# Second group's scores ahead of block 2, x by ScalarE's queue, unread products at once, finer loads of the last group

## What was changed

At the start x and the small biases are loaded by ScalarE's queue, ahead of all else there; `down_raw` is loaded later, behind the second group's rows; the product of the biases moves behind the projections, and three products of a zeroed, unread tile are issued at once. For the second group (m == 1) the scores of its first sequence come ahead of block 2 instead of behind it, those of its second sequence are issued in two halves with one of them in `y_bank`, the denominators go to `up_banks[0]`, VectorE's `k_totals` moves forward, and block 2's gating moves behind the first masks; the filler products `den`, `between` and one of `up` go. For the last group the first piece of expert weights is loaded in the finer way, the second piece is issued two slots earlier and waits for no block of this group, and the last routed block's product with the weights moves from GpSimd to VectorE. The diff, cut to its core (declarations of the new semaphores left out):

```diff
...
 EARLY_COLS, LATE_COLS = slice(0, 128 * EARLY_BLOCKS), slice(128 * EARLY_BLOCKS, 128 * BLOCKS)
-WARM = {"x1": 6, "x1T": 2, "up": 1, "weight": 4, "den": 3, "between": 2}
+WARM = {"x1": 6, "x1T": 2, "up": 1, "weight": 4}
...
         neg_half = sb("neg_half", [128, TILES])
+        unread = sb("unread", [128, 384])
...
         def score_bank(m, i):
-            return (mid_banks + up_banks + [y_bank] + mid_banks)[i] if m == 0 else ([o_bank, work_bank] + mid_banks)[i % QUADS]
+            if m == 0:
+                return (mid_banks + up_banks + [y_bank] + mid_banks)[i]
+            first = y_bank if m == 1 and i == QUADS else o_bank
+            return ([first, work_bank] + mid_banks)[i % QUADS]
+        def den_bank(m):
+            return up_banks[0] if m == 1 else work_bank
...
         def loads_of(p, groups):
-            return 32 * (groups - 1 if p == 0 and groups > 0 else groups)
+            return 32 * (min(groups, GROUPS - 1) - 1 if p == 0 and groups > 0 else groups)
...
             if g == 0 and n in (1, 2, 3):
-                return ((), (0,), (1, 2))[n - 1]
+                return (0, 1, 2) if n == 3 else ()
...
             sp.dma_start(attn_w[:, :], attn_w_d).then_inc(w_attn_loaded, 16)
-            sp.dma_start(attn_cols[:, :], attn_cols_d).then_inc(w_attn_loaded, 16)
...
                 m, f = g + 1, g + 2
-                if front and n == 5:
+                if front and f > 0 and n == 5:
...
                     load_rows(f)
+                    if f == 1:
+                        sp.wait_ge(up_loaded, 16)
+                        sp.sem_inc(apart, 1)
+                        sp.dma_start(down_raw, down_d).then_inc(down_loaded, 16)
...
                     sp.dma_start(up_raw, up_d[:, BLOCKS * 128:2 * BLOCKS * 128]).then_inc(up_loaded, 16)
-                    sp.dma_start(down_raw, down_d).then_inc(down_loaded, 16)
...
                 if mid and n == 16:
-                    if m == 0:
-                        load_first()
+                    if m in (0, GROUPS - 1):
+                        load_first(m, 1 - u)
...
                         load_wide(0, m, 1 - u)
-                if ffn and n == 2:
+                if ffn and n == (2 if g < GROUPS - 1 else 0):
...
                              ).then_inc(x_tok_loaded, 16)
-            def load_first():
-                sp.wait_ge(weight_written, 16)
+            def load_first(g, u):
+                sp.wait_ge(weight_written, 16 * (g + 1))
                 sp.sem_inc(apart, 1)
-                sp.wait_ge(gate_split, 3)
+                if g == 0:
+                    sp.wait_ge(gate_split, 3)
+                else:
+                    sp.wait_ge(hidden_done, ROUTED * g - PIECE)
                 sp.sem_inc(apart, 1)
-                src = weight_d[0].rearrange("(b e) t -> e b t", e=2)
+                src = weight_d[u].rearrange("(b e) t -> e b t", e=2)
...
                     sp.sem_inc(apart, 1)
-                sp.wait_ge(hidden_done, reached(ROUTED * g + (1 if p == 1 else PIECE * (p - 1))))
+                sp.wait_ge(hidden_done, reached(ROUTED * g + (1 if p == 1 and g < GROUPS - 1 else PIECE * (p - 1))))
...
                 return nc.tensor.matmul(out, lhsT, rhs, start=start, stop=stop, **k)
-            pe.wait_ge(w_attn_loaded, 32)
-            pe.wait_ge(setup_chain, 1)
-            mm(mid_banks[0][:, 0:DIM], bv_wide[:, :], woT).then_inc(bias_mm, 1)
+            pe.wait_ge(setup_chain, 2)
+            for _ in range(3):
+                mm(y_bank[:, 0:256], unread[:, 0:128], unread[:, 128:384])
+            pe.wait_ge(w_attn_loaded, 16)
...
                     pe.wait_ge(x1_lo_done, reached(g + 1))
+                if g == 0 and n == 3:
+                    pe.wait_ge(den_copied, 2)
...
                     pe.wait_ge(down_split, 2)
+                    pe.wait_ge(probs_done, SEQS * QUADS + QUADS + 1)
...
                                 last.then_inc(scores_ready, 1)
+            def first_scores(f):
+                if f == 0:
+                    pe.wait_ge(bias_done, 1)
+                    pe.wait_ge(first_masked, 1)
+                else:
+                    pe.wait_ge(kv_copied, SEQS * (f + 1))
+                    pe.wait_ge(weightT_copied, f)
+                    pe.wait_ge(k_scanned, SEQS * (f + 1))
+                pe.wait_ge(k_exp, reached(f + 1))
+                pe.wait_ge(q_masked, reached(f + 1))
+                scores(f, 0, range(QUADS))
+                if f == 0:
+                    scores(f, 1, (0, 1))
...
                     if m > 0:
-                        pe.wait_ge(probs_done, SEQS * QUADS * m + QUADS + 1)
+                        pe.wait_ge(probs_done, SEQS * QUADS * m + (1 if m == 1 else QUADS + 1))
...
                     down(BLOCKS - LAG, g - 1)
-                if ffn and g == 0 and n in (1, 2):
+                if ffn and g == 0 and n == 1:
...
                     pe.wait_ge(qk_sum_done, reached(m + 1))
-                    if m == 1:
-                        keep_warm(WARM["den"])
...
                         pe.wait_ge(kv_copied, SEQS)
+                    elif m == 1:
+                        pe.wait_ge(gated_done, 2)
...
                     for i in range(TILES):
-                        last = mm(work_bank[2 * HEADS * i:2 * HEADS * (i + 1), 0:128],
+                        last = mm(den_bank(m)[2 * HEADS * i:2 * HEADS * (i + 1), 0:128],
...
                         scores(m, 1, (2, 3))
+                    elif m == 1:
+                        for half in range(2):
+                            pe.wait_ge(probs_done, SEQS * QUADS + 2 * (half + 1))
+                            scores(m, 1, (2 * half, 2 * half + 1))
...
                 if mid and n == 2:
-                    if m == 1:
-                        keep_warm(WARM["between"])
...
                         turn_exponentials(m)
+                if g == -2 and n == 11:
+                    pe.wait_ge(setup_chain, 3)
+                    mm(mid_banks[0][:, 0:DIM], bv_wide[:, :], woT).then_inc(bias_mm, 1)
...
                     last.then_inc(weight_turned, 1)
-                if front and n == 16:
-                    if f == 0:
-                        pe.wait_ge(bias_done, 1)
-                        pe.wait_ge(first_masked, 1)
-                    else:
-                        pe.wait_ge(kv_copied, SEQS * (f + 1))
-                        pe.wait_ge(weightT_copied, f)
-                        pe.wait_ge(k_scanned, SEQS * (f + 1))
-                    pe.wait_ge(k_exp, reached(f + 1))
-                    pe.wait_ge(q_masked, reached(f + 1))
-                    scores(f, 0, range(QUADS))
-                    if f == 0:
-                        scores(f, 1, (0, 1))
+                if front and n == 16 and f != 1:
+                    first_scores(f)
+                if m == 0 and mid and n == 16:
+                    first_scores(1)
...
         def _(act):
-            act.wait_ge(w_attn_loaded, 32)
-            act.wait_ge(setup_chain, 2)
+            nc.scalar.dma_start(xT[:, :], xT_d[:, 0:GROUP]).then_inc(xT_loaded, 16)
+            nc.scalar.dma_start(attn_cols[:, :], attn_cols_d).then_inc(cols_loaded, 16)
+            act.wait_ge(setup_chain, 1)
             nc.scalar.activation(rstd1[:, :], neg_half[:, :], ACT.Exp)
+            act.wait_ge(cols_loaded, 16)
...
                     act.wait_ge(gated_done, reached(BLOCKS * g + n + 1))
+                elif g == GROUPS - 1 and block_at(n, g) == ROUTED:
+                    act.wait_ge(last_hidden_done, 1)
...
                     act.wait_ge(inv_done, reached(m))
-                    nc.scalar.activation(den_cols[:, :], work_bank[:, 0:128], ACT.Copy).then_inc(den_copied, 1)
+                    nc.scalar.activation(den_cols[:, :], den_bank(m)[:, 0:128], ACT.Copy).then_inc(den_copied, 1)
...
                 if g == 0 and n == 6:
+                    act.wait_ge(w_attn_loaded, 16)
...
             V = nc.vector
-            dve.wait_ge(w_attn_loaded, 32)
+            V.memset(neg_half[:, :], -0.5).then_inc(setup_chain, 1)
+            V.memset(unread[:, :], 0.0).then_inc(setup_chain, 1)
+            dve.wait_ge(cols_loaded, 16)
             V.tensor_copy(bv_wide[:, :], attn_cols[:, 2:3].to_broadcast([128, 128])).then_inc(setup_chain, 1)
-            V.memset(neg_half[:, :], -0.5).then_inc(setup_chain, 1)
             dve.sem_inc(resid2_done, 1)
-            dve.wait_ge(const_loaded, 48)
-            dve.wait_ge(bias_mm, 1)
-            V.tensor_tensor(row_bias[:, :], mid_banks[0][:, 0:DIM], row_bias[:, :], ALU.add
-                            ).then_inc(bias_done, 1)
+            def rows_bias():
+                dve.wait_ge(const_loaded, 48)
+                dve.wait_ge(bias_mm, 1)
+                V.tensor_tensor(row_bias[:, :], mid_banks[0][:, 0:DIM], row_bias[:, :], ALU.add
+                                ).then_inc(bias_done, 1)
...
                                          ).then_inc(k_scanned, 1)
+            def gating(n, g):
```

(31 more changed lines are left out.)

## The program it belongs to

```python
def attention(x):                       # 16 heads of 8
    q, k, v = exp(x @ Wq.T + bq), exp(x @ Wk.T + bk), x @ Wv.T + bv
    kv = cumsum(k[:, :, :, None] * v[:, :, None, :], axis=1)
    k1 = cumsum(k, axis=1)
    out = einsum('zsD,zsDd->zsd', q, kv) / sum(q * k1, -1, keepdims=True)
    return out @ Wo.T + bo
def ffn(x):                             # 32 experts of 64, a shared one of 128
    s = sigmoid(x @ gate_w.T)           # top 2 of 4 groups, then top 8 experts, by s + gate_bias
    w = 2.5 * s[top8] / sum(s[top8])
    g, u = einsum('th,eih->eti', x, expert_gate), einsum('th,eih->eti', x, expert_up)
    return sum(w * (silu(g) * u @ down.T)) + shared_mlp(x)
x = layernorm(x + attention(x))
x = layernorm(x + ffn(x))
```

## Where the time went without the edit

| | us |
|---|---|
| median of 3 runs | 457.8 (457.75 to 458.01) |
| profiled execution: its time | 457.99 |
| profiled execution: its span | 456.2 |
| PE busy | 425.7 (93%) |
| DVE busy | 345.7 (76%) |
| POOL busy | 290.6 (64%) |
| ACT busy | 275.8 (60%) |

### Profiler output for the unedited kernel

How to read it: one execution, slowest core, us unless ns; L and a number is a source line. 1 busy time by engine, 2 the same in 40 slices (tenths; PEclk the granted TensorE clock), 3 DMA queues, 4 the chain that set the end, 5 groups by cost and what they waited for, 6 DMA issues and landing times.

```text
span 456.2 us, 10923 instructions
## 1 busy us (share of the span) xinstructions
PE 425.7 (93%) x4004; PEld 327.3 (72%) x4004; DVE 345.7 (76%) x912; ACT 275.8 (60%) x536; POOL 290.6 (64%) x217
## 2 busy tenths in 40 slices
PE   5888999999999999999999999999999999798992
PEld 3656787768776887868777787868877787476771
DVE  2648777896979877896968967796968968767653
ACT  3746357763696448763696448863697347445642
POOL 2555368745797368754797377755687467666781
PEclk9999999999999999999999999999999999999997
DMA  7500664145454453245463453245452443348300
GB/s 238 210 1 7 174 129 88 34 94 132 96 124 91 102 117 96 49 94 118 93 138 84 100 128 85 57 99 116 93 139 51 104 102 86 61 100 183 94 24 23
DMA packets 28677, 45.10 MB, mean 99 GB/s; under 512 B 2000, under 2 KB 10320, under 8 KB 28240
## 3 DMA queue, kind: packets, MB, share of 16 engines
q1 hardware_dynamic: 28624, 44.40, 40.9%
HBM read 41.77 MB, written 2.62 MB: 97 GB/s over the span
## 4 chain that ended last, share of the span: by engine, by line
PE 31%; DVE 29%; issue 13%; POOL 11%; ACT 5%; DMA 2%; DVEq 1%; ACTq 0%; SPq 0%; POOLq 0%
PE bank L345 30%; DVE units L955 7%; POOL units L1057 6%; DVE stats L801 2%; DVE hidden_lo L781 2%; DVE top_of_group L842 2%; POOL rstd L1076 2%; DVE bank L835 2%; POOL xT_lo L1083 2%; DVE x L813 2%; DMA weight_wide<-weight_d 1%; ACT v_pair L718 1%; ACT hidden_hi L637 1%; DVE replaced L874 1%; DVE out_sb L967 1%
## 5 line engine op out<-in xcount | busy, mean ns | idle before, releaser
L1057 POOL TENSOR_TENSOR units<-units,weight_wide 128x512 f32<-128x512 f32 x128 | 177.4, 1391 | 115.6 <-DVE units L955 106.7
L656 ACT ACTIVATE units<-bank 128x512 f32<-128x512 f32 x136 | 80.7, 594 | 74.0 <-PE bank L345 73.8
L781 DVE TENSOR_TENSOR hidden_lo<-units,hidden_hi 128x512 fp32r<-128x512 f32 x112 | 99.7, 892 | 23.3 <-ACT hidden_hi L637 23.3
L637 ACT ACTIVATE hidden_hi<-units 128x512 fp32r<-128x512 f32 x136 | 86.0, 633 | 51.1 <-POOL units L1057 49.4
L955 DVE TENSOR_TENSOR units<-bank,units 128x512 f32<-128x512 f32 x136 | 93.1, 685 | 29.8 <-PE bank L345 22.7
L345 PE MATMUL bank<-x_hi,gate_hi 128*128 128x512 f32 x136 | 62.1, 456 | 5.1 <-DVE units L955 4.8
L345 PE MATMUL bank<-x_hi,up_hi 128*128 128x512 f32 x136 | 54.5, 401 | 2.9 <-ACT units L656 2.9
L345 PE MATMUL bank<-hidden_hi,down_hi 128*128 128x512 f32 x136 | 54.9, 404 | 2.5 <-DVE hidden_lo L781 1.3
L345 PE MATMUL bank<-x_lo,gate_hi 128*128 128x512 f32 x136 | 54.1, 397 | 0.0
L345 PE MATMUL bank<-x_hi,gate_lo 128*128 128x512 f32 x136 | 53.9, 396 | 0.0
L345 PE MATMUL bank<-x_hi,up_lo 128*128 128x512 f32 x136 | 53.9, 396 | 0.0
(11 more groups left out here) (125 smaller groups left out, 689.2 us busy)
## 6 DMA issues: line engine op xcount, KB each, us to landing
weight_wide<-weight_d SPq DMA_DIRECT2D x62, 512.0 KB, 6.6
xT<-xT_in SPq DMA_DIRECT2D x8, 256.0 KB, 6.7
x_tok<-x_in SPq DMA_DIRECT2D x8, 256.0 KB, 7.0
out_dram<-out_sb SPq DMA_DIRECT2D x7, 256.0 KB, 2.3
weight_wide<-up_in SPq DMA_DIRECT2D x1, 1088.0 KB, 8.5
up_raw<-up_in SPq DMA_DIRECT2D x1, 1088.0 KB, 10.6
down_raw<-down_in SPq DMA_DIRECT2D x1, 1088.0 KB, 12.8
weight_d<-weightT SPq DMA_DIRECT2D x8, 64.0 KB, 1.6
```

The lines of the kernel that those rows point to most:

```text
L637: nc.scalar.activation(hidden_hi[place(n, g)][:, :], units[place(n, g)][:, :], ACT.Copy).then_inc(hidden_hi_done, 1)
L656: nc.scalar.activation(units[place(n, g)][:, :], up_banks[2 * n % 3][:, :], ACT.Silu).then_inc(silu_done, 1)
L781: V.tensor_tensor(hidden_lo[place(n, g)][:, :], units[place(n, g)][:, :], hidden_hi[place(n, g)][:, :].bitcast(F32), ALU.subtract).then_in ...
L1057: G.tensor_tensor(units[place(n, g)][:, :], units[place(n, g)][:, :], weight_wide[:, w % (2 * PIECE), :], ALU.mult).then_inc(hidden_done, 1)
```

## On the chip

| | before | after |
|---|---|---|
| median of 4 runs (us) | 457.9 (457.75 to 458.41) | 451.56 (450.13 to 451.63) |
| profiled execution: time, span | 457.99, 456.2 | 451.50, 449.7 |
| PE busy | 425.7 | 424.5 |

A forecast was written before the change was run, and what follows sets the result against it. The steady groups were taken as bound by TensorE (busy 93% of the span) and unchanged, so gains elsewhere pass to the end. Start 1.7 + second group 2.6 + last group 1.7 = 6.0 us off 457.8: 451.8 us, range 448.8 to 455.2.

The forecast's parts named there:

- first step: Start: x issued first on ScalarE's queue comes 1.0 us earlier, a possibly faster clock gives 0.7 us; 1.7 us in all.
- the second group's: Second group: scores ahead of block 2's products, second ones by halves; up to 1.9 and 1.25 us go, counted 2.6 us.
- the last group's: Last group: finer, earlier expert weight loads give TensorE back more than 1.15 but under 2.83 us; counted 1.7 us.
- the weight transposition: Second group: it and its copy still stand ahead of the scores, so only 2.6 us is counted.
- the way to the other side: Around 45 to 56 us: without fillers TensorE's clock falls, 5 us more, start gains nothing, about 460 us; slower 0.07.
- a clock that rises or not: Start: unread products may or may not raise TensorE's clock for the passes over x; 0.7 of 1.9 us counted.

## Afterwards

### Why the prediction was right in its total and wrong in its first step

The forecast was 451.8 us (448.8 to 455.2), the measured time 451.56 us. The total was right. Of its three terms the second group's was of the right kind and 0.7 us too small, the last group's was right to 0.1 us, and the start's was wrong.

**The main cause of the gain is the second group's order.** The forecast said 2.6 us: the scores no longer stand behind block 2's products, and the second masks no longer wait for TensorE. The traces show 3.26 us. From the copy of the turned expert weights to block 3's products the kernel took 10.64 us and now takes 7.38 us: the scores start 1.88 us sooner after the copy, the second masks 1.09 us sooner after the scores, the rest 0.29 us sooner after the masks. With this part alone put back, the stage took 10.66 us and the kernel 454.73 us. TensorE's busy share would not have shown it: of the 3.26 us only 0.77 us were its waiting, and 2.49 us its busy time, for the most part filler products that had held the room which block 2's products now take. The forecast held back too much for the weight transposition, which stays ahead of the scores but leaves only 0.68 us between copy and scores.

**Not the removal of the fillers.** The old kernel with only the fillers removed took 460.99 us against 458.46 us. In the old order TensorE was then busy for 1.48 of the 4 us up to 50 us, and its granted clock was 0.50 (1.2 GHz) from there to 56.5 us. This is the way to the other side that the forecast named (a fall of the clock between 45 and 56 us), and it is real. In the changed kernel it did not come: block 2's products lie in the gap, TensorE is busy for all of 45 to 50 us, and the clock reads 1.00. The forecast's number for that case, about 460 us, does not follow from its own terms: 457.8 us and 5 us more, less 2.6 and 1.7 us, give 458.5 us.

**The start failed as a step.** The forecast counted 1.0 us for x "issued first on ScalarE's queue" and 0.7 us as the mean of a clock that rises or not; 1.7 us in all. x and the weights that multiply it were now loaded at the same moment, and each took longer: `attn_w` 4.4 us instead of 2.7 us, x 4.2 us instead of 3.5 us. The passes started 0.21 us sooner. Their clock stayed down (3.74 us against 3.75 us). By the first scores 0.27 us had come of the 1.7 us. What should have been asked: TensorE needs both tiles, so which lands last once both travel together?

**Something else paid for it.** 0.81 us came between 16 and 24 us, of which the forecast said nothing: TensorE's instructions no longer came late. Before, a series of 64 like products broke off for 1.34 us without a releaser; with `down_raw` alone loaded early again, the break was back with 1.17 us and the output projection 0.65 us later. The three kernels traced with that load early have the break (1.17 to 1.61 us), the five with it late do not. The Trainium skill, "Runtime: NRT & Kernel Launch", section "Instruction fetch mechanics", says that an engine's sequencer fetches its instructions itself through a DMA queue, in blocks of 16 KiB. The traces agree: one packet of 16 KB of an instruction queue lies between 17 and 18 us with three weight loads queued (in all three kernels that have them so), between 14 and 16 us with the third held back, and TensorE went on 2.3 to 2.6 us behind the late ones. The same section says that the cost is mostly hidden; here it was not, and the measurement decides. That the packet came late because it stood behind the weight loads is the reading that fits; no run shows the queue itself.

**The last group came out as forecast, from two places.** The forecast said 1.7 us, because expert weights that land sooner shorten TensorE's wait of 1.15 us. Measured were 1.2 us at its first blocks plus 0.4 us at its end. At the first blocks the wait for the copy of y fell to 0.69 us and one of 0.45 us for a Silu went. With the last group's part alone put back (coarse load, later second piece, GpSimd for the last multiplication) its stretch grew by 1.9 us, the kernel took 453.82 us and the wait for the copy of y was 1.16 us again. The forecast put all of it at the first blocks; a fourth came at the end, where VectorE took the last multiplication and 1.32 us of waiting shrank to 0.30 + 0.24 us.

**Open.** The steady groups gave another 0.6 us (shift 4.34 us at 49 us, 4.9 us at 365 us), which no run here explains. It is none of the parts that were put back: from the third to the sixth boundary of the steady groups the kernel before takes 156.1 us, with or without its fillers, and the changed kernel and its five variants 155.5 or 155.6 us. So the forecast's closeness is partly luck: 1.4 us too much at the start, met by 0.8 us of instructions, 0.7 us more in the second group and 0.6 us of drift.

The changed kernel itself is not of one speed: one execution in four took 450.13 us. In the profile of the variant with the second group's part put back, which starts as it does, the passes over x took 1.95 us and everything after came 2.0 us sooner; four unread products instead of three gave 450.40 us, none at all 451.68 us. The Trainium skill, "TensorE: Matmul & The Clock Gate", section "What's actually happening", says that the clock is halved while the engine idles, and that how many products run slow varies between executions of one kernel. On the first the profiles go further: in the old order without fillers the clock fell behind 4 us in which TensorE was busy for 1.48 us and never waited longer than 1.84 us. The second fits 3.74 us and 1.95 us for the same passes behind the same products.

### What to carry to other kernels

Filler products are worth their price only where real work cannot be put in the gap: look for products that are ready and belong later, and issue them between the two halves of what the slow engine must do; then check the granted clock of the stretch behind. When a load is moved to another queue, work out the landing of the last operand, not that of the moved one. And when the first microseconds queue more bytes than are needed soon, look for waits without a releaser inside a series of like instructions: they may be the instructions themselves coming late. In a stage with fillers, count the fillers as waiting.

### What the runs showed of the hardware

- Two loads of 272 and 256 KB issued together at 0.73 us landed after 4.4 and 4.2 us; the first had taken 2.7 us when issued a microsecond ahead.
- The granted clock column reads 1.00 for 0 to 9 us also where the passes over x take 3.75 us instead of 1.88 us, so at the start the durations tell the clock and the column does not. In the kernel before without its fillers the column read 0.50 from 50 to 54 us, and 64 products of the scores took 2.02 us instead of 1.21 us.
- In the kernel before without its fillers TensorE's granted clock read 0.50 from 50 to 56.5 us, after one stretch of 4 us in which it was busy for 1.48 us. The kernel took 2.5 us more, although it had 2.7 us of filler products less.
- In the four places where TensorE waited for 0.84 to 1.61 us in mid-work without a releaser, a 16 KB packet of an instruction queue lies 2.3 to 2.8 us ahead of its going on.
